# Late norms one tile at a time with a shared root, and a re-planned passage from attention to feed-forward

### What is the reference?

```python
x = x + _layernorm(retention(_layernorm(x)))          # block 1, 16 sequences
x = x + _layernorm(_L0_ffn_ref(_layernorm(x), ...))   # block 2
...
def _layer(x, ...):                                    # twice, DEPTH = 2
    h = shift_token(x)
    q, k, v = split(h @ wqkv)
    q, k = rotary_xpos(l2norm(q) * qs, l2norm(k) * ksc)
    x = x + local_attention(q, k, v) @ wo
    h = layernorm(shift_token(x)) * lg + lb
    a, g = split(h @ w1 + b1)
    return x + (a * gelu(g)) @ w2 + b2
```

### What was edited?

The late norms take one tile of one kind in a step, eight steps for a sequence: statistics of the first norm in steps 4 to 7 after the sequence's turn begins, its rows on GpSimd five steps behind, the sum and the second statistics twelve steps behind, the second rows seventeen behind. The Newton roots go: the four variances of a sequence are put behind the 16 sums of squares, and the step's own logarithm, exponent and root step run on 20 columns instead of 16. Loads of later sequences wait for their own sequence's norm alone.

In the passage the fold of the norm scalars begins two to three steps earlier and takes 13 sequences instead of 14, the w1 split is done in two halves inside attention steps 57 and 59, VectorE does an attention step's score maxima ahead of the first normalised sequence, that sequence's eviction is cut in two, the second transpose of a normalised sequence comes later on TensorE, and the subtraction for the lo part comes behind the second gated product.

```diff
-LATE_STATS, LATE_ROOTS, LATE_ADDS, LATE_ROOTS2, LATE_NORMS = 5, 10, 14, 27, 31
+LATE_FROM, LATE_EVERY = TILES, 8
+LATE_ROOT = (4, 17)
+LATE_ROWS = (5, 17)
+LATE_SUM = 12
...
+def late_turn(n, behind, steps=1):
+    s, i = divmod(n - behind - LATE_FROM, LATE_EVERY)
+    return (s, i) if 0 <= s < SEQS - LATE and i < steps else None
...
+def late_root(t):
+    if not t.layer:
+        for kind, behind in enumerate(LATE_ROOT):
+            if late_turn(t.n, behind):
+                return kind
+    return None
...
-        PARTS = ((0, SEQS - 2), (SEQS - 2, SEQS))
+        PARTS = ((0, SEQS - 3), (SEQS - 3, SEQS))
...
-        FOLD = NT - 3
+        FOLD = NT - 5
+        W1_AT = NT - 7, NT - 5
...
# GpSimd
+                if t.n in W1_AT:
+                    k = W1_AT.index(t.n)
+                    cols = slice(k * HID, (k + 1) * HID)
+                    pool.wait_ge(w1_hi, 2 * t.layer + k + 1)
+                    nc.gpsimd.tensor_tensor(w1_hl[:, 1, cols].bitcast(F32R), w1_s[:, cols], w1_hl[:, 0, cols],
+                                            ALU.subtract).then_inc(w1_lo, 1)
...
# ScalarE, in a step
-                    nc.scalar.activation(ln_v[:, :], root[:, :, 3], ACT.Ln).then_inc(ln_done, 1)
+                    cols = 16 if late_root(t) is None else 16 + TILES
+                    nc.scalar.activation(ln_v[:, 0:cols], root[:, 0:cols, 3], ACT.Ln).then_inc(ln_done, 1)
...
# VectorE
+            def late_variances(kind, s):
+                dve.wait_ge(l_aggr[kind], (s + 1) * TILES)
+                nc.vector.tensor_scalar(ss[:, 16:, 0], l_mv[kind][:, :, 1], EPS if kind else ret_c[:, 1:2], None,
+                                        ALU.add).then_inc(l_eps[kind], 1)
+            def late_add(s, i):
+                dve.wait_ge(l_on, s * TILES + i + 1)
+                row = (LATE + s) * TILES + i
+                nc.vector.tensor_tensor(x1[:, row, :], x1[:, row, :], xf[:, row, :], ALU.add).then_inc(l_sum, 1)
+            def late_scalars(kind, s):
+                own = slice(s * TILES, (s + 1) * TILES)
+                nc.vector.tensor_reduce(out=l_y[kind][:, own], in_=root[:, 16:, 0:2], axis=AXX, op=ALU.mult).then_inc(l_root[kind], 1)
...
+            def late_work(t):
+                turn = late_turn(t.n, 0, TILES)
+                if turn:
+                    late_stats(0, *turn)
+                turn = late_turn(t.n, LATE_SUM, TILES)
+                if turn:
+                    late_add(*turn)
+                turn = late_turn(t.n, LATE_SUM + 1, TILES)
+                if turn:
+                    late_aggr(1, *turn)
+            def late_rest(t):
+                turn = late_turn(t.n, 0, TILES)
+                if turn:
+                    late_aggr(0, *turn)
+                turn = late_turn(t.n, LATE_SUM, TILES)
+                if turn:
+                    late_stats(1, *turn)
+                for kind, behind in enumerate(LATE_ROOT):
...
# VectorE, feed-forward
-                    if on(n, 1) and n != 2:
-                        split_hn(g)
...
-                            if n == 2 and c == 2:
+                            if n == 3 and c == 1:
+                                last_moments(l)
+                            if 4 <= n < 8 and c == 1:
+                                last_roots(l, n - 4)
+                            if c == 2 and on(n, 1):
                                 split_hn(g)
...
# VectorE, passage
-                step(late[0], rest=False)
-                dve.wait_ge(ffn_w_in, 16 * N_FFN_W * (l + 1))
-                dve.wait_ge(norm_ready, 2 * l + 1)
-                evict_hn(0)
+                step(late[0], behind_maxima=lambda: evict_hn(0, 0))
+                evict_hn(0, 1)
+                step(late[1], rest=False)
                 dve.wait_ge(hnT_in, l * SEQS + 1)
                 nc.vector.tensor_copy(hnT_hl[:, 0, :].bitcast(F32R), hnT[:, 0:SEQ]).then_inc(hnT_hi, 1)
                 split_hn(l * SEQS + 1)
-                step(late[0], front=False)
-                step(late[1], rest=False)
-                evict_hn(1)
+                evict_hn(1, 0)
+                evict_hn(1, 1)
                 step(late[1], front=False)
...
# TensorE, passage
-                step(t66, behind_values=t_hn[1], between=first_product)
+                step(t66, behind_first=t_hn[1], between=first_product)
```

More of the change, by code:

```diff
@@ L37 @@
 LATE = 11
-LATE_TILES = (SEQS - LATE) * TILES
-LATE_STATS, LATE_ROOTS, LATE_ADDS, LATE_ROOTS2, LATE_NORMS = 5, 10, 14, 27, 31
+LATE_FROM, LATE_EVERY = TILES, 8
+LATE_ROOT = (4, 17)
+LATE_ROWS = (5, 17)
+LATE_SUM = 12
 WARM = 10
@@ L246, in build @@
         sq = sb("sq", [P, 2 * INNER])
[L247 to L250, removed]
+        ss = sb("ss", [P, 16 + TILES, 2])
+        ln_v = sb("ln_v", [P, 16 + TILES])
+        root = sb("root", [P, 16 + TILES, 5])
+        step_s = sb("step_s", [P, 16 + TILES, 2])
         rn = sb("rn", [P, 16])
@@ L289, in build @@
         l_flat = e_tmp[:, :, :].rearrange("p a n -> p (a n)")
[L290 to L297, removed]
+        l_stats = [l_flat[:, k * 6 * TILES:(k + 1) * 6 * TILES].rearrange("p (n k) -> p n k", k=6) for k in range(2)]
+        l_mv = [l_flat[:, (12 + k * 2) * TILES:(14 + k * 2) * TILES].rearrange("p (n k) -> p n k", k=2) for k in range(2)]
+        l_y, l_mean = ([l_flat[:, 16 * TILES + (2 * a + k) * NT // 2:16 * TILES + (2 * a + k + 1) * NT // 2] for k in range(2)]
+                       for a in range(2))
+        n0 = (SEQS - 3) * TILES
         f_root = rz0[:, 0:5 * n0].rearrange("p (n k) -> p n k", k=5)
@@ L321, in build @@
         sum_ready, diff_ready, sq_ready, nb_step = sem("sum_ready"), sem("diff_ready"), sem("sq_ready"), sem("nb_step")
-        l_st, l_aggr, l_newt, l_scal, l_on, l_sum, l_eps = (sem(n) for n in (
-            "l_st", "l_aggr", "l_newt", "l_scal", "l_on", "l_sum", "l_eps"))
+        l_st, l_aggr, l_eps, l_root, l_scal = ([sem(f"{n}{k}") for k in range(2)] for n in (
+            "l_st", "l_aggr", "l_eps", "l_root", "l_scal"))
+        l_on, l_sum = sem("l_on"), sem("l_sum")
         on_ready, x1_ready = sem("on_ready"), sem("x1_ready")
@@ L456, in step @@
                             sp.wait_ge(stream, SEQS * l + 2)
+                        if not l and t.slot == 1 and LATE * TILES - 4 < t.n < NT - TILES:
+                            sp.wait_ge(stream, (t.n + 3) // TILES + 1)
                         fetch(t.back(-3))
                         if t.at(4) and l:
-                            sp.wait_ge(stream, SEQS * (l + 1))
-                        if t.at(10 * TILES) and not l:
                             sp.wait_ge(stream, SEQS * (l + 1))
@@ L518, in step @@
                     between()
-                if not t.layer and isinstance(t.n, int):
+                if not t.layer:
                     late_rows(t.n)
+                if t.n in W1_AT:
[4 more added lines that the diff above has]
+                                            ALU.subtract).then_inc(w1_lo, 1)
                 normalise_p(t.back(2), 1)
             def late_rows(n):
[L526 to L534, removed]
+                for kind, behind in enumerate(LATE_ROWS):
+                    turn = late_turn(n, behind, TILES)
+                    if turn:
+                        s, i = turn
+                        row, k = (LATE + s) * TILES + i, s * TILES + i
+                        if not i:
+                            pool.wait_ge(l_scal[kind], s + 1)
+                        last = nc.gpsimd.tensor_scalar(xf[:, row, :], (x1 if kind else xf)[:, row, :], l_y[kind][:, k:k + 1],
+                                                       l_mean[kind][:, k:k + 1], ALU.mult, ALU.add)
                         if not kind:
                             last.then_inc(l_on, 1)
-                        elif i % TILES == TILES - 1:
+                        elif i == TILES - 1:
                             last.then_inc(stream, 1)
@@ L673, in _ @@
                 ffn(1, 1)
-                pool.wait_ge(w1_hi, l + 1)
-                nc.gpsimd.tensor_tensor(w1_hl[:, 1, :].bitcast(F32R), w1_s[:, :], w1_hl[:, 0, :], ALU.subtract).then_inc(w1_lo, 1)
                 step(Tile(l, SEQS - 1, TILES + 1))
@@ L737, in norms @@
             def norms(t):
-                if t.at(FOLD):
+                if t.n + 1 in W1_AT:
+                    k = W1_AT.index(t.n + 1)
+                    cols = slice(k * HID, (k + 1) * HID)
+                    act.wait_ge(ffn_w_in, 16 * N_FFN_W * (t.layer + 1))
+                    nc.scalar.activation(w1_hl[:, 0, cols].bitcast(F32R), w1_s[:, cols], ACT.Copy).then_inc(w1_hi, 1)
+                if t.at(FOLD - 1):
                     act.wait_ge(f_diff, t.layer + 1)
@@ L786, in exponents @@
                     act.wait_ge(ss_ready, b.done())
-                    nc.scalar.activation(ln_v[:, :], root[:, :, 3], ACT.Ln).then_inc(ln_done, 1)
+                    cols = 16 if late_root(t) is None else 16 + TILES
```

(113 more changed lines are left out.)

### What does the profiler show before the change?

One profiled execution on the slowest core, in us unless ns is written; L12 is line 12 of the kernel. 1 busy time (PEld: TensorE's weight loads), 2 busy tenths in 40 slices (PEclk: granted clock), 3 DMA queues, 4 the chain that ended last, 5 costly groups with the idle time before them and its releaser, 6 DMA issues.

```text
span 1419.0 us, 42209 instructions
## 1 busy us (share of the span) xinstructions
PE 1354.5 (95%) x14991; PEld 1093.2 (77%) x15023; DVE 1089.9 (77%) x3151; ACT 1177.0 (83%) x3843; POOL 1034.0 (73%) x969
## 2 busy tenths in 40 slices
PE   7999999998999999989998999999999999989997
PEld 6987767776777777777886777777777777777786
DVE  6868989999888888865547788888888888874666
ACT  5768988888999999975656999999999999985685
POOL 5867778887998888772324888888888878782575
PEclk9999999999999999999999999999999999999999
DMA  5101211111111111101001211111111111100112
GB/s 162 48 9 43 54 35 36 39 40 35 35 41 37 43 36 44 34 13 40 0 1 27 56 38 42 36 43 38 41 38 41 37 39 39 36 20 1 30 31 60
DMA packets 73903, 53.91 MB, mean 38 GB/s; under 512 B 40060, under 2 KB 58464, under 8 KB 73696
## 3 DMA queue, kind: packets, MB, share of 16 engines
q1 hardware_dynamic: 72016, 49.70, 14.5%
q10 hardware_dynamic: 1680, 1.52, 0.4%
HBM read 9.26 MB, written 4.19 MB: 9 GB/s over the span
## 4 chain that ended last, share of the span: by engine, by line
PE 68%; ACT 17%; DVE 7%; issue 5%; DMA 1%; POOL 1%; SPq 0%; DVEq 0%; ACTq 0%; POOLq 0%
PE ps L1677 12%; ACT prob L710 9%; PE ps L1833 9%; PE ps L1714 8%; PE ps L1689 8%; PE ps L1738 6%; PE ps L1758 6%; PE ps L1800 5%; PE ps L1853 4%; PE ps L1703 3%; ACT sq L728 2%; PE ps L1778 2%; ACT kT L764 2%; DMA x<-in_x_dram 1%; ACT va L770 1%
## 5 line engine op out<-in xcount | busy, mean ns | idle before, releaser
L710 ACT ACTIVATE prob<-ps,smax 128x128 f32<-128x128 f32 x1024 | 366.8, 394 | 18.8 <-DVE smax L1331 18.8
L1337 DVE TENSOR_TENSOR sT<-ps,tab 128x512 f32<-128x512 f32 x512 | 325.9, 678 | 45.3 <-ACT sq L728 44.8
L560 POOL TENSOR_TENSOR prob<-prob,rsum 128x512 f32<-128x512 f32 x256 | 266.6, 1042 | 115.9 <-DVE rsum L1323 115.4
L545 POOL TENSOR_TENSOR qk_sum<-sT 128x1024 f32<-128x1024 f32 x128 | 303.7, 2372 | 47.8 <-DVE sT L1337 32.0
L1677 PE MATMUL ps<-wqkv_hl,hT 128*128 128x512 f32 x1152 | 330.2, 413 | 0.0
L553 POOL TENSOR_TENSOR qk_sum<-qk_sum,rn 128x512 f32<-128x512 f32 x256 | 262.0, 1045 | 49.5 <-DVE rn L1391 44.7
L710 ACT ACTIVATION_READ_ACCUMULATOR prob<-ps,smax 128x1 f32 x1024 | 240.0, 234 | 0.0
L1677 PEld LDWEIGHTS ps<-wqkv_hl,hT 128*128 128x128 f32 x1152 | 197.8, 189 | 28.6 <-issue 0.2
L1331 DVE TENSOR_REDUCE smax<-ps 128x4 f32<-128x512 f32 x256 | 174.6, 682 | 54.6 <-PE ps L1714 54.4
L719 ACT ACTIVATE pT<-ps 128x512 f32<-128x512 f32 x256 | 163.2, 638 | 63.8 <-PE ps L1689 63.5
L1689 PE MATMUL ps<-id_f,prob 128*128 128x128 f32 x1024 | 165.2, 284 | 10.4 <-POOL prob L560 6.5
(11 more groups left out here) (216 smaller groups left out, 2461.3 us busy)
## 6 DMA issues: line engine op xcount, KB each, us to landing
vb<-va SPq DMA_DIRECT2D x224, 128.0 KB, 2.3
x<-in_x_dram SPq DMA_DIRECT2D x16, 256.0 KB, 2.8
xpair<-xf SPq DMA_DIRECT2D x64, 64.0 KB
xpair<-xf SPq DMA_DIRECT2D x64, 63.5 KB
out_dram<-x SPq DMA_DIRECT2D x15, 256.0 KB, 2.3
wqkv_s<-in_wqkv_dram SPq DMA_DIRECT2D x1, 768.0 KB, 4.5
wqkv_s<-in_wqkv_dram ACTq DMA_DIRECT2D x1, 768.0 KB, 4.3
w_s<-in_w_dram SPq DMA_DIRECT2D x2, 341.0 KB
```

The costliest lines, as they stand in the source:

```text
L545: nc.gpsimd.tensor_tensor(qk_sum[:, :, :], qk_c[:, :, :], qk_s[:, :, :], ALU.add).then_inc(summed, 1)
L560: nc.gpsimd.tensor_tensor(part, part, rsum[:, a * PAIRS:(a + 1) * PAIRS].unsqueeze(2).to_broadcast([P, PAIRS, P]), ALU.mult).then_inc(pn_r ...
L710: last = nc.scalar.activation(prob[:, j, :], ps[:, 3 + a, i * P:(i + 1) * P], ACT.Exp, bias=smax[:, j:j + 1], accum_out=psum_p[:, j:j + 1])
L1337: return nc.vector.tensor_tensor(dst[:, w, :].rearrange("p a (h d) -> p a h d", d=DH)[:, :, :, to:to + n], ps[:, w, :].rearrange("p a (h d ...
```

### How fast was the old version?

| what | us |
|---|---|
| median of three runs | 1423.24 (1421.49 to 1423.52) |
| the profiled execution, its own time | 1420.78 |
| its span | 1419.0 |
| PE, DVE, ACT, POOL busy | 1354.5, 1089.9, 1177.0, 1034.0 |

### Did it help?

The kernel needs nearly the same time, 0.14% more.

The change makes no useful difference: 1424.36 us median (1423.59 to 1426.86) against 1423.15 us (1421.01 to 1424.93) for the kernel before, run on the same chip. The ratio is 1.0014, 95% interval 1.0007 to 1.0020, so it is very slightly slower. The forecast was 1409 us.

A forecast was written before the change was run, and what follows sets the result against it. The prediction took the scalar engine and TensorE as near full in attention, with late norms' VectorE work exceeding that engine's free time in a step. It summed 1423 - 9 - 5 = 1409 us, between 1400 and 1418.

The forecast's parts named there:

- 9 in the late norms: Attention with late norms: removing Newton roots and spreading the work keeps 11 or 12 of 21 us, a gain of 9 us.
- 5 in the passage: Passage: maxima first and weights split earlier return about half the TensorE waits, 2.6 us a layer, 5 us in two layers.
- their cost before at 21 us: Attention before the change: 36 steps of 8.3 us while late norms run, against 7.7 us otherwise, cost some 21 us.
- What was expected to stay: Late norms after the change: 1.4 us of VectorE work in sum steps, 0.5 us in others, keep 11 or 12 us.
- The sums: Late norms: ten two-tile sums at 1.15 us become twenty of one tile, nearly 20 us if mostly wait.
- The price of the other side: Small VectorE sums and variances each wait a microsecond in over fifty steps, earlier fold delays last attention steps: 1426 us; slower 0.05.

### Why was the prediction wrong?

The change was forecast to gain 14 us, 9 in the late norms and 5 in the passage, and it gained nothing: the ratio to the kernel before is 1.0014 (1.0007 to 1.0020).

**The main cause: the lo part behind the second gated product.** This step of the change had no term in the sum at all; the forecast looked at the passage and not at the feed-forward steps that follow it. TensorE multiplies a normalised sequence in two parts, a hi part and the lo part that is left when the hi part is subtracted. In each step VectorE used to make the lo part of the next sequence as soon as its hi part was there. After the change it first makes two gated products, whose buffers are released only by the second feed-forward matmuls of the step before, and TensorE's next product waits for the lo part. What had been independent became one chain, and a steady step went from 7.27 to 8.16 us in layer 0 and from 7.67 to 8.16 us in layer 1. With the lo part alone put back ahead of the gated products, the ratio fell from 1.0014 to 0.9934, which is 11.4 us (the intervals leave some 8 to 15 us), and TensorE's idle time ahead of the product fell from 23.8 to 7.3 us. The rival reading, that the Newton roots between the products delay them, accounts for little: with the roots alone put back the ratio was 0.9998, 2.3 us less.

The 11.4 us are a net figure. In the mean of an execution TensorE's granted clock was 0.996 to 0.998 in the changed kernel, 0.992 to 0.995 with the lo part put back, and 0.989 to 0.994 in the kernel before, where executions at 0.989 took 1421.8 to 1422.8 us and those at 0.994 took 1417.5 to 1417.6 us. So the longer steps by themselves are likely to have cost more, and a clock that fell less gave a part of it back. Why it fell less was not tested.

**The late norms: the mechanism was right, the size was off.** The forecast put their cost before at 21 us, from 36 steps of 8.3 us against 7.7 us. Step by step, against the same steps of layer 1, the trace gives 15.5 us: ordinary steps alternate between 7.55 and 8.2 to 8.3 us, 7.9 us in the mean and not 7.7 us (the 150 us that were read hold 19.0 steps and not 19.4), so each of 36 steps was charged 0.15 to 0.2 us too much. What was expected to stay, 11 or 12 us, did about stay: ten steps of layer 0 are 0.7 to 1.3 us longer, 10.4 us together. So the gain by the trace is 5 us and not 9; with the new late norms alone the kernel measured a ratio of 0.9961 (0.9947 to 0.9975), 5.5 us.

**The sums were rightly distrusted.** The forecast said that twenty sums of one tile could cost nearly 20 us if the 1.15 us of a paired sum were mostly a wait. They took 21.7 us of VectorE's time, 1.09 us each in the mean: ten took 0.28 or 0.29 us, and ten that met a wait took 1.62 to 2.25 us. These ten, in the steps that open a pair of tiles, are what cost the kernel time: there a subtraction comes first, GpSimd's sum of the rotated parts has begun, and the late sum holds VectorE, and the maxima behind it, until that ends. With the twenty sums done by GpSimd instead, at 0.46 us each, the kernel measured 0.9939 (0.9920 to 0.9959), 10.6 us less than the change whole, and the ten long steps were gone. The Trainium skill, SBUF — State Buffer, section "Who interferes with whom", states that a VectorE instruction with two inputs in SBUF contends with a GpSimd instruction that reads SBUF. The trace agrees: 0.28 us when the sum begins ahead of GpSimd's, 1.62 to 2.25 us when it begins behind it, each time ending 0.15 us after GpSimd's.

**The passage, without the lo part.** A gain of 5 us was forecast. The lo part put back measured 0.9934 and the late norms alone 0.9961; the difference, 0.27%, is about 3.8 us for the maxima first, the early w1 split, the earlier fold and the rest together. That is a difference of two runs, the intervals overlap (0.9910 to 0.9958 and 0.9947 to 0.9975), and the parts were not run one by one, so its size and its source stay open. Part of it goes with the clock: at one mean clock, 0.992, two executions with the lo part put back took 1412.76 and 1414.40 us and three with the late norms alone 1414.49 to 1415.15 us, 1.3 us apart in the mean. The sign is as forecast; the 5 us are not shown.

**The price of the other side.** The forecast gave 1426 us for the case that every small sum and variance waits a microsecond and the earlier fold delays the last steps. The time came out near that (1424.36 us), but for another reason: the sums did wait about a microsecond and attention of layer 0 was still 5 us shorter; the loss lay in the feed-forward steps.

The account of the whole is: late norms -5.5 us, rest of the passage about -3.8 us, lo part +11.4 us, together +2.1 us, and 1.0014 is +2.0 us. The first is measured by making that part alone, the last by undoing one thing; the middle one is what is left, so the agreement is no proof of it.

### What carries over to other kernels?

When an instruction is moved in an engine's fixed order, ask what the instructions now ahead of it wait for: a cheap operation put behind one that waits for another engine inherits that wait, and hands it to its own reader. Price each moved line in the steady loop that repeats it, here thirteen feed-forward steps a layer, and not only in the passage that the change is about. Splitting work into smaller operations helps only if an operation's time is work; where it is a wait, twice the operations can mean twice the waits: here five of ten paired sums waited before, and ten of twenty single ones after.

### What did the runs show of the hardware?

How long VectorE was held by GpSimd went in these traces not by the size of VectorE's operation but by how much of GpSimd's was left: an addition of a constant to 4 columns took 0.92 us in the mean for one norm and 0.69 us for the other (130 to 430 us), though such an addition, to 20 columns in the kernel before, took 0.17 us where it met no wait, and a sum of 128 columns took from 0.28 to 2.25 us. The operation that multiplies mean and root on 4 columns took 0.55 us in the mean where the like on 20 columns had taken 0.18 us before.
